# Six decoder layers on one core: layer a is prepared beside layer e, and layer f's inner rows move to the tile of the bfloat16 parts

### Which function is being tuned?

```python
def reference(x, ctx, mask, ...):
    x = _layernorm(x + _L0_attn_ref(x, ...))            # layer a
    x = _layernorm(x + _L0_xattn_ref(x, ctx, ctx, ...)) # layer b
    x = _layernorm(x + _L0_ffn_ref(x, ...))             # layer c: 8 experts, the best 2 weighted
    x = _layernorm(x + _L1_attn_ref(x, ...))            # layer d: delta rule, filters, gate
    x = _layernorm(x + _L1_xattn_ref(x, ctx, ctx))      # layer e
    x = _layernorm(x + _L1_ffn_ref(x, ...))             # layer f
    return x

def _L0_attn_ref(x, ...):          # a: 16 heads of 16
    h = layernorm(x) * ln_w + ln_b
    q, k, v = rope(h @ w_q), rope(h @ w_k), h @ w_v
    qk = q @ k^T / 4
    t = 1 + qk + 0.5 * qk * qk     # in place of exp
    return (t / sum(t)) @ v @ w_o

def _L1_xattn_ref(Q, K, V):        # e: 16 heads of 16, no projections
    return softmax(Q @ K^T / 4) @ V

def fp4_linear(x, w):              # both rounded to FP4 by blocks of 16
    return fp4_quant_dequant(x) @ fp4_quant_dequant(w)^T

def _L1_ffn_ref(x, w_gate, w_up, w_down):   # f: 256 -> 704 -> 256
    h = silu(fp4_linear(x, w_gate)) * fp4_linear(x, w_up)
    return fp4_linear(h, w_down)
```

### Which lines change?

Layer a's input load, norm, projections, rotation and splitting move ahead, beside e's transposes and maxima; a's value projection and transposes follow e's scores. a's scores are interleaved with f's gate and up products and its rounding. f's inner rows move from `pt` to `split`, a's normed input has its own use of `yf`, the attention output `on` and the maxima's parts move from `rest` to slots 6 and 7 of `pt`. Because f overwrites `split`, four memsets in `f_res` restore its constant columns in every step, and b's mask columns are written after them. `f_down` and `f_res` come after `a_apply`, and b's splitting waits for them. All order lists were rewritten to fit; the amount of other arithmetic is the same. Of the lists only the start of TensorE's and VectorE's for the full steps is shown.

```diff
+ONE = """
+a_load e_in e_part1 e_part2 e_turnq e_turnk a_norm a_proj a_rope e_max0 e_max1 e_max2 e_max3 e_shift a_part1 e_again a_part2
+""".split() + E_[10:-1] + """
+a_v a_turnq a_turnk e_out e_res e_apply f_in a_score0a a_score0b f_up0 a_score1a a_score1b f_up1 a_weigh0 a_score2a a_score2b
+a_weigh1 a_score3a a_score3b f_round0 a_weigh2 a_weigh3 f_round1 a_out b_in b_ctx a_res a_apply f_down b_x f_res b_proj
+""".split() + B_[:2] + ["f_apply"] + B_[2:] + ["b_res", "b_apply"]
...
     ("tensor", None, """
-d_in c_in c_gate d_proj c_comb c_up0a c_up0b e_max0 e_max1 c_down0a e_max2 e_max3 c_down0b c_up1a e_again c_up1b
-c_down1a e_score0a e_score0b e_score1a e_score1b e_weigh0 e_score2a e_score2b e_weigh1 e_score3a c_down1b e_score3b
...
+d_in c_in a_norm c_gate a_proj d_proj e_max0 c_comb e_max1 c_up0a e_max2 c_up0b e_max3 c_down0a c_down0b e_again
+c_up1a e_score0a e_score0b e_score1a e_score1b e_weigh0 e_score2a c_up1b e_score2b e_weigh1 c_down1a c_down1b
+e_score3a d_token e_score3b c_up2a e_weigh2 e_weigh3 a_v e_out c_up2b d_chan c_down2a c_down2b c_up3a d_gram f_in
+a_score0a c_up3b a_score0b d_grams f_up0 a_score1a c_down3a a_score1b c_down3b f_up1 c_up4a a_weigh0 a_score2a c_up4b
+a_score2b a_weigh1 c_down4a a_score3a c_down4b a_score3b d_one4 f_round0 a_weigh2 a_weigh3 c_up5a f_round1 d_two4
+a_out d_twb4 b_in d_one5 b_ctx d_two5 a_res d_twb5 f_down d_one6 b_x c_up5b b_proj d_two6 c_down5a c_down5b d_scan0
...
     ("vector", None, """
...
+e_part1 e_part2 d_proj a_norm a_proj c_gate a_rope e_max0 e_max1 c_comb e_max2 e_max3 e_shift a_part1 a_part2 c_down0b
+d_conv d_silu c_down1b d_token d_norm e_out e_res d_gram e_apply f_in c_down2b d_grams d_fir0 f_up0 d_fir1 d_fir2
+c_down3b f_up1 f_round0 d_fir3 f_round1 d_one4 d_fir4 d_two4 d_twb4 d_one5 a_out d_fir5 c_down4b d_two5 b_ctx a_res
+a_apply d_twb5 f_res b_proj b_part1 b_part2 f_apply d_fir6 c_down5b d_sums d_turn b_max0 b_max1 b_max2 b_max3 b_shift
...
-                s.on = s.rest[:, :, 0:H, :].rearrange("p t h d -> p t (h d)")
...
+                s.on = slot(6).rearrange("p (t d) -> p t d", t=T)
...
-        f_h = flat_pt[:, 0:T * FF].rearrange("p (t n) -> p t n", t=T)
...
+        flat_split = at_.split[:, :, :, :, :].rearrange("p t i h x -> p (t i h x)").bitcast(F32)
+        f_xm = flat_pt[:, 0:FF]
...
+        f_h = flat_split[:, 0:T * FF].rearrange("p (t n) -> p t n", t=T)
+        f_m = flat_split[:, T * FF:(T + 1) * FF]
+        f_hT = flat_split[:, (T + 1) * FF:(T + 1) * FF + FCH * S].rearrange("p (c s) -> p c s", c=FCH)
...
                 yield "f_res"
+                if b + LAG["f"] < NB:
+                    dve.wait_ge(*xo["x2_ready"](b + LAG["f"]))
                 residual(b, "f_y", yf, x6)
+                dve.memset(a.split[:, :, 0, :, MASK0:MASK0 + 3], 1.0)
+                dve.memset(a.split[:, :, 0, :, MAX0:MAX0 + 3], 0.0)
+                dve.memset(a.split[:, :, :, :, SLOT:PITCH], 0.0)
+                dve.memset(a.split[:, :, 1, :, MAX0:MAX0 + 3], 1.0)
                 ln_stats(b, "f", "f", yf)
```

More of the change, by code:

```diff
@@ L105 @@
     ("sync", None, """
-e_in e_turnq e_turnk e_again a_norm a_turnq d_blocks a_turnk d_place f_apply b_turnq b_turnk b_again
+a_load e_in e_turnq e_turnk a_norm e_again a_turnq a_turnk d_blocks d_place f_apply b_turnq b_turnk b_again
 """),
     ("sync", 0, """
-a_norm a_turnq a_turnk b_turnq b_turnk b_again
+a_load a_norm a_turnq a_turnk b_turnq b_turnk b_again
 """),
     ("sync", 1, """
-a_norm a_turnq a_turnk b_turnq b_turnk b_again
+a_load a_norm a_turnq a_turnk b_turnq b_turnk b_again
 """),
     ("sync", 2, """
-a_norm a_turnq a_turnk d_blocks d_place b_turnq b_turnk b_again
+a_load a_norm a_turnq a_turnk d_blocks d_place b_turnq b_turnk b_again
 """),
@@ L123 @@
     ("gpsimd", None, """
-a_norm e_res d_norm d_blocks f_res a_res d_out d_res c_res b_res
+a_norm d_norm e_res d_blocks a_res f_res d_out d_res c_res b_res
 """),
@@ L145 @@
[L145 to L149, removed]
@@ new lines @@
+a_score2b a_weigh1 c_down4a a_score3a c_down4b a_score3b d_one4 f_round0 a_weigh2 a_weigh3 c_up5a f_round1 d_two4
+a_out d_twb4 b_in d_one5 b_ctx d_two5 a_res d_twb5 f_down d_one6 b_x c_up5b b_proj d_two6 c_down5a c_down5b d_scan0
+c_up6a d_scan1 d_scan2 d_scan3 d_turn d_gate b_max0 d_gated b_max1 c_up6b b_max2 d_logit b_max3 c_down6a c_down6b
+b_again d_mix c_up7a b_score0a b_score0b b_score1a c_up7b b_score1b b_weigh0 b_score2a c_down7a b_score2b b_weigh1
+b_score3a d_out b_score3b b_weigh2 b_weigh3 d_res b_out c_down7b b_res
@@ L156 @@
+b_again b_score0a b_score0b b_score1a b_score1b b_weigh0 b_score2a b_score2b b_weigh1 b_score3a b_score3b b_weigh2
 b_weigh3 b_out b_res w_turn4 w_scale
@@ L158 @@
     ("tensor", 1, """
[L159 to L163, removed]
+c_in a_norm c_gate a_proj c_comb c_up0a c_up0b c_down0a c_down0b c_up1a a_v c_up1b c_down1a c_down1b c_up2a c_up2b
+a_score0a c_down2a a_score0b c_down2b a_score1a c_up3a c_up3b a_score1b a_weigh0 a_score2a c_down3a a_score2b a_weigh1
+a_score3a c_down3b a_score3b a_weigh2 a_weigh3 c_up4a a_out b_in c_up4b b_ctx a_res c_down4a c_down4b b_x c_up5a
+b_proj c_up5b c_down5a c_down5b c_up6a c_up6b c_down6a c_down6b c_up7a b_max0 c_up7b b_max1 b_max2 b_max3 c_down7a
+b_again c_down7b b_score0a b_score0b b_score1a b_score1b b_weigh0 b_score2a b_score2b b_weigh1 b_score3a b_score3b
 b_weigh2 b_weigh3 b_out b_res
@@ L174 @@
+a_weigh3 c_up5a d_one4 a_out b_in d_two4 b_ctx a_res d_twb4 c_up5b d_one5 b_x d_two5 b_proj c_down5a c_down5b d_twb5
+d_one6 d_two6 c_up6a d_scan0 c_up6b d_scan1 d_scan2 b_max0 d_scan3 b_max1 d_turn d_gate b_max2 d_gated b_max3 c_down6a
+d_logit c_down6b b_again c_up7a d_mix b_score0a b_score0b b_score1a c_up7b b_score1b b_weigh0 b_score2a d_out
+b_score2b b_weigh1 b_score3a d_res b_score3b b_weigh2 b_weigh3 c_down7a b_out c_down7b b_res
 """),
     ("tensor", 16, """
-d_in c_in c_gate d_proj c_comb c_up0a c_up0b c_down0a c_down0b c_up1a c_up1b e_max0 d_token c_down1a c_down1b c_up2a
@@ L177 @@
[L177 to L181, removed]
+d_in c_in c_gate d_proj e_max0 c_comb e_max1 c_up0a e_max2 e_max3 c_up0b c_down0a e_again c_down0b e_score0a e_score0b
@@ new lines @@
+e_score1a c_up1a e_score1b e_weigh0 e_score2a d_token e_score2b e_weigh1 e_score3a e_score3b e_weigh2 e_weigh3 c_up1b
+e_out d_chan c_down1a d_gram c_down1b d_grams c_up2a f_in c_up2b c_down2a f_up0 c_down2b c_up3a f_up1 c_up3b c_down3a
+c_down3b d_one4 c_up4a c_up4b f_round0 c_down4a c_down4b c_up5a d_two4 f_round1 d_twb4 d_one5 c_up5b d_two5 c_down5a
+d_twb5 d_one6 d_two6 d_scan0 d_scan1 d_scan2 c_down5b d_scan3 d_turn d_gate d_gated f_down d_logit c_up6a c_up6b d_mix
+c_down6a c_down6b c_up7a c_up7b d_out c_down7a d_res c_down7b
@@ L188 @@
+e_weigh0 e_score2a e_score2b e_weigh1 e_score3a e_score3b e_weigh2 e_weigh3 e_out f_in d_one4 d_two4 f_up0 f_up1
+d_twb4 f_round0 d_one5 f_round1 d_two5 f_down d_twb5 d_one6 d_two6 d_scan0 d_scan1 d_scan2 d_scan3 d_turn d_gate
+d_gated d_logit d_mix d_out d_res
 """),
     ("scalar", None, """
-e_part1 d_in c_in e_part2 c_gate d_proj c_comb c_up0a c_up0b e_again c_up1a c_up1b e_score0a e_score0b e_score1a
-e_score1b e_score2a e_score2b d_silu e_weigh1 e_score3a e_score3b e_weigh3 d_token c_up2a c_up2b f_in a_rope f_up0
@@ L192 @@
[L192 to L195, removed]
+e_part1 e_part2 d_in c_in a_rope c_gate d_proj c_comb c_up0a c_up0b a_part1 e_again a_part2 e_score0a e_score0b
@@ new lines @@
+e_score1a e_score1b e_score2a c_up1a c_up1b d_silu e_score2b e_weigh1 e_score3a d_token e_score3b e_weigh3 a_v c_up2a
+c_up2b d_chan d_gram f_in a_score0a a_score0b c_up3a c_up3b f_up0 a_score1a a_score1b f_up1 c_up4a a_weigh0 a_score2a
+a_score2b c_up4b a_weigh1 a_score3a a_score3b f_round0 a_weigh3 f_round1 b_in a_res d_one6 b_x c_up5a c_up5b d_two6
+b_part1 b_part2 d_scan0 d_scan1 d_scan2 d_scan3 d_turn c_up6a d_gated c_up6b b_again d_weight b_score0a b_score0b
+b_score1a c_up7a b_score1b c_up7b b_score2a b_score2b b_weigh1 b_score3a b_score3b d_out b_weigh3 b_res
@@ L218 @@
-e_weigh3 c_up4a c_up4b c_up5a c_up5b f_in f_up0 d_one6 d_two6 d_scan0 f_up1 d_scan1 d_scan2 d_scan3 d_turn d_gated
-f_round0 c_up6a d_weight f_round1 c_up6b d_out c_up7a c_up7b
+e_part1 e_part2 c_in d_in c_gate d_proj c_comb c_up0a c_up0b e_again e_score0a e_score0b e_score1a d_silu e_score1b
+e_score2a d_token e_score2b e_weigh1 e_score3a e_score3b e_weigh3 c_up1a c_up1b d_chan d_gram c_up2a f_in c_up2b f_up0
+f_up1 c_up3a c_up3b c_up4a c_up4b f_round0 c_up5a c_up5b f_round1 d_one6 d_two6 d_scan0 d_scan1 d_scan2 d_scan3 d_turn
@@ L232 @@
+d_logit d_weight c_down6b d_mix d_ms d_out b_out d_res c_down7b c_res d_apply b_res c_apply b_apply
 """),
     ("vector", 0, """
-a_norm a_proj a_rope a_part1 a_part2 w_gu0 w_gu1 w_gu2 w_gu3 a_out b_ctx a_res a_apply b_proj b_part1 b_part2 b_max0
-b_max1 b_max2 b_max3 b_shift w_dn0 w_dn1 w_scale b_out b_res b_apply
+a_norm a_proj a_rope a_part1 w_gu0 a_part2 w_gu1 w_gu2 w_gu3 w_dn0 a_out b_ctx a_res a_apply b_proj b_part1 b_part2
```

(105 more changed lines are left out.)

102 lines of the change are left out of this document (40 added, 62 removed).

### What does the profiler show before the change?

The page is one execution under the profiler, slowest core; times in us unless marked ns, Lnnn a source line. Parts: engine busy times, 40 slices in busy tenths (PEclk is TensorE's granted clock), DMA queues, the critical chain, the costliest instruction groups (busy, mean ns, idle before and its releaser), DMA issues.

```text
span 3647.3 us, 49503 instructions
## 1 busy us (share of the span) xinstructions
PE 3133.5 (86%) x18500; PEld 2337.8 (64%) x18500; DVE 2402.2 (66%) x5671; ACT 1395.9 (38%) x2889; POOL 358.3 (10%) x710
## 2 busy tenths in 40 slices
PE   4788989898888989889898988989898898998765
PEld 2466767576576757667576675757667675776552
DVE  5436667585766758576675857667576775857674
ACT  2334433434444343443434343333434334342321
POOL 1002001010100101010010101001010010102110
PEclk7799899999999989999899999999999998998876
DMA  3434333234323323432342343224234322341201
GB/s 102 87 84 105 78 88 68 76 71 88 85 59 90 82 69 81 85 84 54 78 103 68 82 84 82 56 76 100 74 71 89 88 57 76 81 95 48 48 12 24
DMA packets 592813, 275.94 MB, mean 76 GB/s; under 512 B 464808, under 2 KB 555072, under 8 KB 592576
## 3 DMA queue, kind: packets, MB, share of 16 engines
q1 hardware_dynamic: 490176, 138.53, 20.1%
q10 hardware_dynamic: 102400, 134.23, 12.0%
HBM read 156.55 MB, written 14.68 MB: 47 GB/s over the span
## 4 chain that ended last, share of the span: by engine, by line
PE 54%; DVE 22%; ACT 8%; issue 6%; DMA 4%; POOL 3%; SPq 2%; ACTq 0%; DVEq 0%; POOLq 0%
PE bank L885 20%; PE bank L1089 7%; PE bank L960 6%; PE bank L937 5%; ACT pt_f L1349 3%; DVE region L1966 3%; DMA qT_f<-rest_f 2%; PE bank L920 2%; ACT split_f L1360 2%; DVE nm_f L1706 2%; PE bank L1171 2%; PE bank L1250 2%; SPq L696 2%; PE bank L952 1%; DVE yc L1890 1%
## 5 line engine op out<-in xcount | busy, mean ns | idle before, releaser
L1349 ACT ACTIVATE pt_f<-bank 128x512 f32<-128x512 f32 x768 | 418.0, 596 | 356.2 <-PE bank L937 352.3
L885 PE MATMUL bank<-xTc,c_w 128*128 128x256 f32 x2048 | 522.6, 407 | 7.8 <-DVE yc L1890 6.7
L1089 PE MATMUL bank<-c_w,c_hb 128*128 128x256 f32 x2048 | 512.0, 397 | 1.6 <-ACT c_hb L1478 0.4
L885 PEld LDWEIGHTS bank<-xTc,c_w 128*128 128x128 f32 x2048 | 404.6, 204 | 76.7 <-DVE yc L1890 10.9
L1706 DVE TENSOR_REDUCE nm_f<-bank 128x2 f32<-128x512 f32 x512 | 315.3, 683 | 206.9 <-PE bank L920 206.1
L1089 PEld LDWEIGHTS bank<-c_w,c_hb 128*128 128x128 f32 x2048 | 395.2, 200 | 64.1 <-ACT c_hb L1478 8.9
L1966 DVE SCALAR_TENSOR_TENSOR region<-vpad,cols,region 128x256 f32<-128x256 f32 x1024 | 425.4, 486 | 0.0
L937 PE MATMUL bank<-qT_f,kT_f 102*128 102x256 bf16 (+1 forms) x1536 | 305.4, 317 | 110.4 <-ACT pt_f L1349 42.2
L1478 ACT ACTIVATE c_hb<-bank,cols 128x256 f32<-128x256 f32 x512 | 214.6, 471 | 339.3 <-PE bank L885 338.8
L937 PEld LDWEIGHTS bank<-qT_f,kT_f 102*128 102x128 bf16 (+1 forms) x1536 | 121.9, 104 | 309.7 <-ACT pt_f L1349 138.9
L960 PE MATMUL bank<-pt_f,v_f 128*32 128x256 f32 x3072 | 235.8, 436 | 0.0
(11 more groups left out here) (309 smaller groups left out, 5060.2 us busy)
## 6 DMA issues: line engine op xcount, KB each, us to landing
c_w<-in_c_w ACTq DMA_DIRECT2D x256, 512.0 KB, 5.0
gram_scratch<-region SPq DMA_DIRECT2D x32, 256.0 KB, 2.3
x<-in_x SPq DMA_DIRECT2D x16, 256.0 KB, 5.7
x<-in_ctx SPq DMA_DIRECT2D x16, 256.0 KB, 5.9
ctxb<-in_ctx SPq DMA_DIRECT2D x16, 256.0 KB, 2.7
out_dram<-x SPq DMA_DIRECT2D x16, 256.0 KB, 2.2
qT_f<-split_f SPq DMA_TRANSPOSE x192, 3.4
kT_f<-split_f SPq DMA_TRANSPOSE x192, 3.4
```

What stands on the lines that cost most here:

```text
L885: mm = pe.matmul(out_ap, l, r, start=(i == 0), stop=(i == len(pairs) - 1))
L1089: mm = pe.matmul(PS[use][:, t * D:(t + 1) * D], c_hb[:, k, t * P:(t + 1) * P], c_w2[:, e % W_SLOTS, k, :], start=(k == 0), stop=(k == HC - 1))
L1349: act.activation(dst, PS[use].rearrange("p (c s) -> p c s", c=c), func, **kw).then_inc(*PS.drained(use))
```

### How long did it take before?

| what | value |
|---|---|
| time, median of 3 runs (lowest to highest) | 3648.71 us (3646.9 to 3649.24) |
| time of the profiled execution | 3649.02 us |
| its span | 3647.3 us |
| TensorE matmul (PE) busy | 3133.5 us, 86% |
| TensorE weight load (PEld) busy | 2337.8 us, 64% |
| VectorE (DVE) busy | 2402.2 us, 66% |
| ScalarE (ACT) busy | 1395.9 us, 38% |
| GpSimd (POOL) busy | 358.3 us, 10% |
| mean granted TensorE clock | 0.893 of full speed |

### Faster or slower?

New time over old: 0.9873, so faster.

The changed kernel takes 3602.06 us (median of 4 runs, 3591.62 to 3607.14), against 3647.81 us (4 runs, 3643.39 to 3649.24) before. The ratio is 0.9873, with a 95% interval of 0.9849 to 0.9897: about 46 us, or 1.3%, faster.

A forecast was written before the change was run, and what follows sets the result against it. The prediction took TensorE to bound the kernel where the change acts. About 50 us of removed waits plus 15 us of other small waits, minus 25 us added, gave 40 us less: 3608 us, range 3550 to 3665 us.

The forecast's parts named there:

- The matmuls themselves stay as they are; what can change is their waits: On TensorE, matmuls busy 186.74 us of a 208 us step stay unchanged; perfect order could win only about 21 us per step.
- The waits counted as removed: TensorE's waits for a's norm (13.8 us), f's gate products (8.3) and f's rounding (16.5) nearly all go: 38.6 us.
- The 12 us for ScalarE's emptying of banks: Of 30.4 us that score products waited for ScalarE to empty a bank, a's share, a third to a half, goes.
- The wait for the DMA of e's maxima: With one product of c beside it instead of two, TensorE waits 2 us more in each of 12 steps, about 25 us.
- The 15 us allowed for other small waits: Other small waits were to shrink because the serial stream becomes shorter: 15 us less.
- Memsets and rotation hidden on VectorE: The memsets and the rotation ahead of e's maxima load VectorE, busy 142.08 us of 208, but were taken as hidden.
- The strongest contrary case: VectorE work delays e's maxima and b's transposes: 4 us more per step over 13 steps, against 30 us gain: about 3671 us.

### Why was the prediction right, and where it was wrong?

The prediction was 3608 us, 40 us less; it measured 3602 us, 46 us less. The direction and the size came out, but the sum behind them did not hold: over the full steps the gain was 85 us, twice what was forecast and for the most part not in the waits that were counted, and the last steps took 38 us of it back, where nothing was forecast. That the total fits is luck.

**The main cause.** The full steps became 6.6 us shorter (215.0 to 208.5 us in the mean of 12 with the same work), and what follows the last full step became 38 us longer. The gain comes first from the new places of c's and d's products: they are spread between e's maxima and scores, where the old list had put several of them in a block in front of the scores. With these places alone the old kernel took 3590.8 us, 58 us less. The overlap that the change is named after, with the old places, took 3690.5 us, 42 us more. With both, and the old lists in the two steps before the last, it took 3563.4 us, 85 us less. So the overlap is worth 27 us once the places are new, and a loss otherwise. The loss at the end is the rewritten lists of those two steps: with the old lists there, 38.7 us came back (3602.1 to 3563.4 us), because the new ones put f's products and roundings into d's serial chain.

**"The matmuls themselves stay as they are; what can change is their waits"** is the step that failed most. Of the 78.6 us that 12 full steps with the same products won, 62.7 us are busy time of TensorE and 15.9 us are waits. The table is summed from the traces over these 12 steps, in us; the lower level of TensorE's granted clock is 1.2 GHz, the higher 2.4 GHz.

| kernel | length | TensorE busy | of it at the lower clock | no product |
|---|---|---|---|---|
| before | 2580.3 | 2310.6 | 407.8 | 269.7 |
| new places of c and d alone | 2531.1 | 2280.6 | 370.4 | 250.5 |
| overlap alone | 2620.7 | 2314.0 | 431.9 | 306.8 |
| the change (both) | 2501.7 | 2247.9 | 351.1 | 253.8 |

The busy time that is gone was almost all at the lower clock (407.8 to 351.1 us). The lower clock wasn't granted for less time, 423 us before and 437 us after, but more of it now falls on waits: all 63.6 us of the wait for a's norm lie in it. d's projections show what a product pays. Before, they were busy for 92.7 us, 57.9 of them at the lower clock; after, they stand behind a's and were busy for 62.2 us, all at the higher. a's query and key projections went the other way, from 44.4 us at the higher clock to 67.1 us, 48.1 of them at the lower.

With the new places alone the score products of e and b gained most, from 142.1 us (63.0 at the lower clock) to 120.2 us (15.1). In the old kernel TensorE waited 2.48 us ahead of e's first scores, and its granted clock was 0.61 of full speed over the 17 us of these scores; in the changed kernel the wait is 0.99 us and the clock 0.85 over 23 us. That the shorter wait is what keeps the clock up was not tested by itself. The table by stretch, before:

```profile
1774.00:1791.00 17.00, 15.92 (x106) 7.31 (x107) 3.47 (x6) 10.64 (x19) 0.00 (x0) 0.61 0.01 4
```

and after:

```profile
1732.80:1756.00 23.20, 21.30 (x145) 13.58 (x146) 14.02 (x32) 13.91 (x25) 2.90 (x1) 0.85 0.28 70
```

Longer groups shorten the busy time too. In the timeline of TensorE before, eight products of e's maxima in a row were busy for 1.04 us, 0.13 us each, and two between two waits for 0.39 us:

```profile
1755.32 1.04 PE L920 MATMUL bank<-kT_f,qT_f 99*128 99x256 bf16 x8
1756.56 0.39 PE L920 MATMUL bank<-kT_f,qT_f 99*128 99x256 bf16 x2 [0.20 <-DVE nm_f L1706]
```

From the sums above, one of the 288 products of d's projections took 0.22 us at the higher clock and about 0.46 us at the lower. By this factor of two an estimate is that half of the 56.7 us at the lower clock, some 28 us, is the clock, and the other 34 of the 62.7 us is grouping. No run separated the two.

The Trainium skill says in "Trainium Kernel Development and Optimization", Performance Expectations, that matmul busy time is a bad metric for how close a kernel is to the roofline, because matmuls are pipelined. The traces agree that it isn't a fixed amount: the same products were busy for 2310.6 us and for 2247.9 us.

**The waits counted as removed (38.6 us for a's norm, f's gate and f's rounding).** Two of the three went: f's rounding (16.5 us) and f's gate (8.3 us) have left the list. a's norm did not: its wait rose from 13.8 to 63.6 us. The prediction took it for granted that products of c and d would cover it; TensorE's list has only the transposes of their inputs ahead of it, and ScalarE makes e's parts before it copies d's and c's inputs out of their banks. With a's norm moved behind d's projections the kernel took 3607.7 us, no less: TensorE then waited 4 us a step for c's input. The cost stayed at the start of the step.

**The 12 us for ScalarE's emptying of banks, as a's share,** were right: in the 12 steps of the table a's score products waited 12.4 us for it before and not at all after. The whole row fell by 7.7 us only (30.4 to 22.7 us), because the score products of e and b waited more, 22.0 us in place of 17.1.

**The wait for the DMA of e's maxima, forecast 25 us longer,** became 17 us shorter (29.6 to 12.7 us). The forecast looked at what stood beside the wait on TensorE. The length of the transfer itself changed: 6.1 us before, beside two loads of an expert's weights, and 2.4 us after, with none beside it (the rows are below).

**The 15 us allowed for other small waits** came out near (about 17 us in 12 steps), as a sum of larger moves both ways: 15 us less for e's maxima and 17 us less for a bank of b's projections, but 15.3 us for a DMA of d's inverse, 13.0 us for f's rounded input and 12.7 us for a bank of f's up products, all three new.

**Memsets and rotation hidden on VectorE:** no wait for them shows in the full steps. The strongest contrary case, that they would delay e's maxima and b's transposes, did not come: TensorE's wait for the maxima fell from 17.2 to 2.7 us, and for a transpose it waited once, 0.4 us. No run took them out.

**What the prediction left out** are the ends. It summed full steps alone, which it also took to be 208 us where they were 215 us. From step 16 on the change cost 37.8 us. The measured sum is 85 us less and 38 us more; the forecast came out right because a gain that was too small by half met a loss that was not seen.

**What the overlap does.** With the new places but with f's products and roundings ahead of a's scores the kernel took 3760.2 and, in a second order, 3810.0 us; in the second TensorE waited 118.4 us in 12 steps for f's roundings. This points to a's scores as what runs beside f's roundings once c's products have gone to e; that a better order without them would do as well was not ruled out. The new lists behind e's output, in b above all, were not tried apart from the overlap; the 27 us and the 42 us hold both.

### What carries over to other kernels?

When a change rewrites the order lists, time the new order alone on the old code first: here it gave about as much as the whole change. Ask of each moved product what it covered at its old place, since an overlap pays only when the work that it frees goes to another wait. And sum the first and last steps by themselves, since an order that is good for the full steps can put an uncritical layer into the chain that sets the end.

### What did the runs show of the hardware that was not expected?

**A 24 KB transfer took 2.5 times as long beside weight loads.** In the chain of waits before, in a full step:

```profile
1984.64 6.10 DMA qT_f<-rest_f
```

and in the chain after:

```profile
1730.29 2.44 DMA qT_f<-pt_f
```

In the same step before, ScalarE's queue issued two loads of 512 KB around the transfer's start at 1984.64 us; the timeline of that queue:

```profile
1984.26 0.38 ACTq L1456 DMA_DIRECT2D c_w<-in_c_w  x1
1984.68 0.48 ACTq L1458 DMA_DIRECT2D c_w<-in_c_w  x1
```

Before, two input loads of 256 KB follow 0.8 and 1.3 us after the transfer as well; two runs tell them apart from the weights. With the new places of c's and d's products alone, the input loads follow as before and the weights do not stand beside it: 2.43 us. With the overlap alone, the weights stand beside it and the input loads do not: 5.52 us. The chains of these two, in this order:

```profile
1742.38 2.43 DMA qT_f<-rest_f
```

```profile
1576.59 5.52 DMA qT_f<-pt_f
```

The table by stretch has a DMA share of 0.74 around this wait before, in another step (1767 to 1774 us), and of 0.02 in its counterpart after (1724 to 1732 us). The Trainium skill says in "Trainium Kernel Development and Optimization", Key Constraints, that transfers issued from SyncE's, ScalarE's and GpSimd's queues run on the same 16 DMA engines and interleave. That bears on these rows, which show the size of it for a small transfer that TensorE waits for.

**The same step can take 208.3 or 214.4 us.** With the new places of c's and d's products alone, two steps behind each other took 208.3 and 214.4 us, with 20.4 us and 21.7 us without a matmul; the busy time of the same 1154 products is 187.93 us at a granted clock of 0.93 and 192.67 us at 0.91.

**Two of the 12 like steps of the changed kernel were longer for another reason.** Most took 205 to 208 us; one took 214.9 and one 212.2 us. In both TensorE waited for a DMA of d's inverse, up to 8.5 us, and GpSimd was busy for 30 us in place of 21. The table by stretch, the longer step and the one behind it:

```profile
1088.10:1303.00 214.90, 187.31 (x1156) 144.53 (x1155) 147.95 (x354) 86.38 (x181) 30.16 (x42) 0.90 0.34 79
1303.00:1510.80 207.80, 188.09 (x1156) 144.16 (x1155) 148.14 (x354) 86.20 (x180) 21.36 (x42) 0.91 0.36 82
```

The cause stays open.
